# Blocks of 10, 12 and 8 key tiles, and the factor of the softmax spread by another engine

**Trace summary.** How to read it: one execution, slowest core, us unless ns; L and a number is a source line. 1 busy time by engine, 2 the same in 40 slices (tenths; PEclk the granted TensorE clock), 3 DMA queues, 4 the chain that set the end, 5 groups by cost and what they waited for, 6 DMA issues and landing times.

```text
span 1003.9 us, 36328 instructions
## 1 busy us (share of the span) xinstructions
PE 947.2 (94%) x15619; PEld 681.7 (68%) x15619; DVE 753.9 (75%) x2013; ACT 583.5 (58%) x1556; POOL 199.6 (20%) x127
## 2 busy tenths in 40 slices
PE   4999999999999999999999999999999899588998
PEld 3777766777677776677676677777666575354886
DVE  5577657777777777767777777877789979756995
ACT  4265646664666466546656565556567655523874
POOL 5212202220222012201221121112111100001697
PEclk9999989999999999999999999999999989589999
DMA  8211211031112111211121111112111122950591
GB/s 214 91 45 44 33 46 44 4 74 44 45 44 34 45 44 46 32 44 44 46 32 44 44 52 27 44 45 57 21 44 45 23 77 86 306 190 1 170 357 49
DMA packets 85681, 69.73 MB, mean 69 GB/s; under 512 B 55424, under 2 KB 75792, under 8 KB 82064
## 3 DMA queue, kind: packets, MB, share of 16 engines
q1 hardware_dynamic: 85520, 67.42, 22.4%
HBM read 67.14 MB, written 0.26 MB: 67 GB/s over the span
## 4 chain that ended last, share of the span: by engine, by line
PE 77%; DVE 10%; POOL 4%; issue 4%; ACT 2%; SPq 1%; DMA 1%; POOLq 0%; DVEq 0%; ACTq 0%
PE bank_k L461 13%; PE bank_v L456 13%; PE bank_k L456 13%; PE bank_v L461 11%; PE bank_o L521 9%; PE bank_s L488 8%; POOL expert_lo L938 4%; DVE probT L1000 3%; DVE prob L989 3%; PE bank_s L710 2%; ACT prob L784 1%; PE bank_a L499 1%; PE bank_t L480 1%; PE bank_t L488 1%; DMA raw<-in_ctx_rest 1%
## 5 line engine op out<-in xcount | busy, mean ns | idle before, releaser
L784 ACT ACTIVATE prob<-prob,neg_max 128x384 f32<-128x384 f32 (+2 forms) x576 | 330.1, 576 | 253.4 <-DVE neg_max L1016 253.4
L989 DVE CUSTOM_DVE_ANT_0 prob<-bank_s,mask_sb,neg_max 128x384 f32<-128x384 f32 (+2 forms) x288 | 155.7, 578 | 174.8 <-PE bank_t L488 125.3
L911 POOL TENSOR_TENSOR c_lo<-raw,c_hi 128x512 fp32r<-128x512 f32 (+1 forms) x100 | 128.9, 1291 | 638.4 <-ACT c_hi L749 638.4
L1000 DVE STREAM_TRANSPOSE probT<-prob 128x1536 f32<-128x1536 f32 (+2 forms) x144 | 234.4, 1628 | 3.3 <-ACT prob L784 1.1
L989 DVE CUSTOM_DVE_ANT_0 prob<-bank_t,mask_sb,neg_max 128x384 f32<-128x384 f32 (+2 forms) x288 | 155.0, 575 | 0.0
L521 PEld LDWEIGHTS bank_o<-probT,v_ring 128*32 128x32 f32 x6272 | 95.3, 112 | 48.9 <-issue 41.0
L488 PE MATMUL bank_s<-k_ring,q_sb 32*32 32x384 f32 (+1 forms) x2048 | 112.4, 485 | 11.1 <-DVE nm_raw L989 5.6
L488 PE MATMUL bank_t<-k_ring,q_sb 32*32 32x384 f32 (+1 forms) x2048 | 115.6, 487 | 0.0
L521 PE MATMUL bank_o<-probT,v_ring 128*32 128x64 f32 x6272 | 107.5, 224 | 8.2 <-issue 5.9
L784 ACT ACTIVATION_READ_ACCUMULATOR prob<-prob,neg_max 128x1 f32 x576 | 109.0, 189 | 0.0
L456 PE MATMUL bank_k<-c_hi,wk_hi 128*128 128x512 f32 (+1 forms) x200 | 81.1, 405 | 14.9 <-POOL c_lo L911 14.9
(11 more groups left out here) (233 smaller groups left out, 1456.5 us busy)
## 6 DMA issues: line engine op xcount, KB each, us to landing
raw<-in_ctx_rest SPq DMA_DIRECT2D x24, 1024.0 KB, 5.0
expert<-in_wg SPq DMA_DIRECT2D x16, 512.0 KB, 5.1
expert<-in_wu SPq DMA_DIRECT2D x16, 512.0 KB, 6.2
expert<-in_wd SPq DMA_DIRECT2D x16, 512.0 KB, 7.5
mask_sb<-in_mask SPq DMA_DIRECT2D x112, 48.0 KB, 2.3
wk_nat<-in_wkT SPq DMA_DIRECT2D x4, 256.0 KB, 6.5
wv_nat<-in_wvT SPq DMA_DIRECT2D x1, 1024.0 KB, 5.5
wq_nat<-in_wq SPq DMA_DIRECT2D x4, 256.0 KB, 7.3
```

The costliest lines, as they stand in the source:

```text
L784: nc.scalar.activation(held, held, ACT.Exp, bias=neg_max[s % 2][:, n:n + 1], scale=-1.0, accum_out=row_sum[s % 2][:, n:n + 1]).then_inc(pr ...
L911: nc.gpsimd.tensor_tensor(c_lo[c % 2][:, cc, 0:w], raw[c % 2][:, cc, 0:w], c_hi[c % 2][:, cc, 0:w].bitcast(F32), ALU.subtract)\
L989: nc.vector.tensor_tensor_reduce(out=prob[u % PROB_SLOTS][:, r, 0:w], in0=ps_head[r][:, 0:w], in1=mask_sb[:, t, 0:w], scale=-1.0, scalar=n ...
L1000: nc.vector.transpose(probT[p % 2][:, :, 0:tiles_of(s), Q * (u % 2):Q * (u % 2 + 1)], prob[u % PROB_SLOTS][:, :, 0:cols_of(s)] .rearrange( ...
```

**Timings so far.**

- time, median of 3: 1005.69 us (1004.17 to 1005.93)
- profiled execution: 1005.6 us, span 1003.9 us
- TensorE busy: 947.2 us (94%)
- VectorE busy: 753.9 us (75%)
- ScalarE busy: 583.5 us (58%)
- GpSimd busy: 199.6 us (20%), its subtraction of 128x512 takes 1,291 ns
- chain that ended last: PE 77%, DVE 10%, POOL 4%, issue 4%
- granted TensorE clock: 0.974 mean; 0.83 in 800 to 820 us, 0.50 in 860 to 880 us

**Reference program.**

```python
# x: 128 x 512, ctx: 12544 x 512, 16 heads of 32; linear with 8-bit weights for wq and wo
q = w8a8(layernorm(x), wq, bq)
k = ctx @ wk.T + bk
v = ctx @ wv.T + bv
s = q @ k.T / sqrt(32) + mask          # per head, 128 x 12544
x = x + w8a8(softmax(s) @ v, wo, bo)
x = x + gated_linear_attention(layernorm(x))   # 8 heads, one chunk of 128
x = x + mixture_of_experts(layernorm(x))       # 16 experts, top 2
```

**Change tried.** The blocks become 10, six times 12, and twice 8 tiles, so the first begins after 13 groups instead of 9 and scores in three pieces (chunks of 256, 512, 512 keys). The places of the key ring and the order of the groups follow, and a block's third chunk has its first key group one place earlier. The factor is spread by GpSimd over the 32 columns of each head, and TensorE turns it with four transposes, after the apply step of a block's first pair. The division by the softmax sum is done behind the last transposition, on VectorE, without a turn on TensorE. The experts' first seven loads all wait for the last apply step, and the third chunk is loaded ahead of `wo`.

```diff
-K_PIECES = 13
+K_PIECES = 12
...
 def chunks_of(s):
-    return (0, 1) if s == 0 else (23, 24) if s == BLOCKS - 1 else (3 * s - 1, 3 * s, 3 * s + 1)
+    return tuple(range(3 * s, 3 * s + 3)) if s < BLOCKS - 2 else tuple(range(NB - 2 * (BLOCKS - s), NB - 2 * (BLOCKS - s) + 2))
...
+for _s in range(BLOCKS - 2):
     _a, _b, _c = chunks_of(_s)
-    GROUPS += [(_a, k) for k in range(8)] + [(_b, k) for k in (0, 1, 4, 5, 6, 7)] + [(_c, k) for k in (0, 1)]\
-        + [(_b, 2), (_b, 3)] + [(_c, k) for k in (4, 5, 6, 7, 2, 3)]
+    GROUPS += [(_a, k) for k in range(parts_of(_a))] + [(_b, k) for k in (0, 1, 4, 5, 6)] + [(_c, 0), (_b, 7)]\
+        + [(_c, 1), (_b, 2), (_b, 3)] + [(_c, k) for k in (4, 5, 6, 7, 2, 3)]
+_a, _b = chunks_of(BLOCKS - 2)
+GROUPS += [(_a, k) for k in range(8)] + [(_b, k) for k in (0, 1, 4, 5, 6, 7, 2, 3)]
...
+SPLITS = {}
+for _c in range(2, NB):
+    for _k in range(CC):
+        _late = block_of(_c) < BLOCKS - 2 and _c == chunks_of(block_of(_c))[-1]
+        SPLITS.setdefault(first_group(_c) - (4, 3, 2, 2)[_k] if _late else first_group(_c) - 5 + _k, []).append((_c, _k))
...
 def groups_at(p):
 
     s, q = p // PAIRS, p % PAIRS
-    if s == 0:
-        return 9 + (5 * q + 1) // 2
-    if s < BLOCKS - 2:
-        return 29 + 24 * (s - 1) + 3 * q
+    if s < BLOCKS - 3:
+        return 13 + 24 * s + 3 * q
+    if s == BLOCKS - 3:
+        return 157 + (0, 3, 6, 8, 10, 12, 15, 17)[q]
     if s == BLOCKS - 2:
-        return 173 + (0, 3, 6, 8, 10, 12, 14, 16)[q]
+        return 176 + (0, 2, 4, 6, 8, 10, 12, 13)[q]
     return 190 + (0, 2, 4, 5, 6, 7, 8, 8)[q]
...
+            load_ctx(2)
             sp.dma_start(wo_nat[:, :, :], wo).then_inc(wo_landed, 16)
...
-            sp.wait_ge(applied, PAIRS * (BLOCKS - 1))
-            for e in range(2):
-                load_expert(e)
             sp.wait_ge(projected, ALL_GROUPS)
...
-            sp.wait_ge(scored, HEADS * ALL_UNITS)
-            for e in range(2, 4):
-                load_expert(e)
             sp.wait_ge(applied, ALL_PAIRS)
-            for e in range(4, EXPERT_SLOTS):
+            for e in range(EXPERT_SLOTS):
                 load_expert(e)
...
             def turn_factor(s):
-                pe.wait_ge(factor_ready, s + 1)
+
+                pe.wait_ge(factor_spread, NT * (s + 1))
                 if s >= 1:
                     pe.wait_ge(scaled, 2 * s)
-                turn_columns(factor, bank["a"]).then_inc(factor_turned, 1)
+                for g in range(G):
+                    tr = nc.tensor.transpose(bank["a"][:, g * T:(g + 1) * T],
+                                             spread[:, g, :, :].rearrange("p r d -> p (r d)"), ident[:, :])
+                tr.then_inc(factor_turned, 1)
...
                 score(2 * p)
-                if p % PAIRS == 0 and p > 0:
-                    turn_factor(p // PAIRS - 1)
                 for n in todo[0:1]:
                     project(n, 0)
                     project(n, 1)
                 score(2 * p + 1)
                 if p >= 2:
                     apply(p - 2)
+                if p % PAIRS == 0 and p > 0:
+                    turn_factor(p // PAIRS - 1)
...
+            apply(ALL_PAIRS - 2)
             turn_factor(BLOCKS - 1)
-            for p in range(ALL_PAIRS - 2, ALL_PAIRS):
-                apply(p)
+            apply(ALL_PAIRS - 1)
...
-            pe.wait_ge(inv_ready, 1)
-            turn_columns(inv_l, bank["s1"]).then_inc(inv_turned, 1)
...
+            def spread_factor(s):
+
+                pool.wait_ge(factor_ready, s + 1)
+                for tile in range(NT):
+                    rows = slice(Q * tile, Q * (tile + 1))
+                    per_head = factor[rows, :].rearrange("p (g t r) -> p g t r", g=G, t=NT)[:, :, tile, :]
+                    nc.gpsimd.tensor_copy(spread[rows, :, :, :], per_head.unsqueeze(3).to_broadcast([Q, G, HEADS, D]))\
+                      .then_inc(factor_spread, 1)
+
             for c in range(1, NB):
+                if c > chunks_of(1)[-1] and c == chunks_of(block_of(c))[0]:
+                    spread_factor(block_of(c) - 2)
                 split(c)
+            for s in range(BLOCKS - 2, BLOCKS):
+                spread_factor(s)
...
                 mask_unit(2 * p)
                 if p >= 1:
                     turn(2 * p - 2)
+                mask_unit(2 * p + 1)
                 if q == 0 and s >= 1:
                     rescale(s - 1)
-                mask_unit(2 * p + 1)
                 if q == 1 and s >= 1:
+                    fold_sums(s - 1)
                     fold(s - 1)
...
-            nc.vector.tensor_tensor(flat, flat, bank["s1"][:, :], ALU.mult).then_inc(o_ready, 1)
+            for tile in range(NT):
+                rows = slice(Q * tile, Q * (tile + 1))
+                sums = bank["s0"][rows, 0:COLUMNS].rearrange("p (g t r) -> p g t r", g=G, t=NT)[:, :, tile, :]
+                ins = nc.vector.reciprocal(inv_l[rows, :].rearrange("p (g r) -> p g r", g=G), sums)
+            link(ins)
             dve.wait_ge(pe_done, 1)
-            link(nc.vector.tensor_tensor(t0[:, :], bank["t0"][:, :], bv_b[:, :], ALU.add))
+            link(nc.vector.tensor_tensor(t0[:, :].rearrange("p (h d) -> p h d", h=H),
+                                         bank["t0"][:, :].rearrange("p (h d) -> p h d", h=H),
+                                         inv_l[:, :].unsqueeze(2).to_broadcast([P, H, D]), ALU.mult))
+            link(nc.vector.tensor_tensor(t0[:, :], t0[:, :], bv_b[:, :], ALU.add))
```

More of the change, by code:

```diff
@@ L54 @@
 EXPERT_SLOTS = 7
-RING = {(0, 0): (0, 1), (0, 1): (2, 1), (0, 2): (4, 1), (0, 3): (6, 1),
[7 rows of a table removed]
+RING = {(0, 0): (0, 1), (0, 1): (3, 1), (0, 2): (6, 1), (0, 3): (9, 1),
[7 rows of a table added]
         (8, 0): (0, 1), (8, 1): (2, 1), (8, 2): (0, 1), (8, 3): (2, 1)}
@@ L78, in chunks_of @@
 def chunks_of(s):
-    return (0, 1) if s == 0 else (23, 24) if s == BLOCKS - 1 else (3 * s - 1, 3 * s, 3 * s + 1)
+    return tuple(range(3 * s, 3 * s + 3)) if s < BLOCKS - 2 else tuple(range(NB - 2 * (BLOCKS - s), NB - 2 * (BLOCKS - s) + 2))
 def block_of(c):
-    return 0 if c < 2 else min((c + 1) // 3, BLOCKS - 1)
+    return min(c // 3, BLOCKS - 2) if c < NB - 2 else BLOCKS - 1
 def cols_of(s):
@@ L95, in tiles_before @@
     return 0 if c == 0 else 2 + 4 * (c - 1)
-GROUPS = [(0, k) for k in range(6)] + [(1, k) for k in (0, 1, 4, 5, 6, 7, 2, 3)]
-for _s in range(1, BLOCKS - 1):
+GROUPS = []
+for _s in range(BLOCKS - 2):
     _a, _b, _c = chunks_of(_s)
-    GROUPS += [(_a, k) for k in range(8)] + [(_b, k) for k in (0, 1, 4, 5, 6, 7)] + [(_c, k) for k in (0, 1)]\
-        + [(_b, 2), (_b, 3)] + [(_c, k) for k in (4, 5, 6, 7, 2, 3)]
+    GROUPS += [(_a, k) for k in range(parts_of(_a))] + [(_b, k) for k in (0, 1, 4, 5, 6)] + [(_c, 0), (_b, 7)]\
+        + [(_c, 1), (_b, 2), (_b, 3)] + [(_c, k) for k in (4, 5, 6, 7, 2, 3)]
+_a, _b = chunks_of(BLOCKS - 2)
+GROUPS += [(_a, k) for k in range(8)] + [(_b, k) for k in (0, 1, 4, 5, 6, 7, 2, 3)]
 _a, _b = chunks_of(BLOCKS - 1)
@@ L168, in perceiver_kernel @@
         K_AT = CTX_AT + 32 * KiB
-        WO_AT = K_AT + 2 * KiB * K_PIECES
+        WO_AT = K_AT + 2 * KiB * K_PIECES + 2 * KiB
         V_AT = WO_AT + 8 * KiB
@@ L184, in perceiver_kernel @@
         drop = at(BASE + 5376, "drop", [P, COLUMNS])
-        inv_l = at(BASE + 5632, "inv_l", [P, COLUMNS])
+        inv_l = at(BASE + 5632, "inv_l", [P, H])
         neg_max = [at(BASE + 5888 + 256 * i, f"neg_max{i}", [P, COLUMNS]) for i in range(2)]
@@ L207, in perceiver_kernel @@
         mask_sb = at(M_AT, "mask_sb", [P, NT, COLS])
+        spread = at(K_AT + 2 * KiB * K_PIECES, "spread", [P, G, HEADS, D])
         q_sb = at(Q_AT, "q_sb", [P, G, T])
@@ L310, in perceiver_kernel @@
         factor_ready = sem("factor_ready")
+        factor_spread = sem("factor_spread")
         factor_turned = sem("factor_turned")
@@ L317, in perceiver_kernel @@
         inv_ready = sem("inv_ready")
-        inv_turned = sem("inv_turned")
         o_ready = sem("o_ready")
@@ L476, in score @@
                         if s == 0:
-                            for c, off in ((0, 0), (1, width_of(0))):
-                                n = width_of(c) // Q
+                            for c in chunks:
+                                n, off = width_of(c) // Q, Q * tiles_before(c)
                                 keys = k_ring[rows, piece_of(c, g), 0:P * n].rearrange("p (j k) -> p j k", j=n)
@@ L562, in _ @@
             mm.then_inc(q_made, 1)
-            project(8, 0)
-            project(8, 1)
+            for n in range(8, groups_at(0)):
+                project(n, 0)
+                project(n, 1)
             pe.wait_ge(q_ready, 1)
@@ L608, in _ @@
             pe.wait_ge(wo_kept, 2)
-            pe.wait_ge(o_ready, 1)
+            pe.wait_ge(folded, BLOCKS)
             for g in range(G):
@@ L770, in evict_and_split @@
                 evict(n)
-                for c in range(2, NB):
-                    if 0 <= n - first_group(c) + 5 < CC:
```

(21 more changed lines are left out.)

**Predicted.** TensorE was taken to set the pace from 41 us, VectorE to limit the seventh twelve-tile and last blocks; 10 + 4 + 9 - 5 - 6 - 21 - 3 - 4 = -16 us gave 990 us, range 980 to 1000.

**After the run.** Change in run time: -0.72%.

The changed kernel takes 999.26 us (median of four, 997.34 to 999.33) against 1005.81 us (1004.17 to 1008.57): ratio 0.9928, 95% interval 0.9902 to 0.9953. The profiled execution spans 996.3 us at a mean granted clock of 0.983.

The account below looks back on a forecast made before the run.

Parts of the forecast that it names:

- the first block's scores: First block, three pieces instead of two: 512 more score matmuls at 20 ns each add 10 us.
- the new turn of the softmax factor and its place: Block heads: four transposes replace small matmuls, -6 us; last block no longer waits 3.4 us for its factor, -3.
- the end: Kernel end: second turn and one result pass go, expert loads stop competing, factor wait partly stays: -4 us.
- The turned factor: Turning the factor: 1.57 us of small matmuls becomes some 0.6 with four transposes, -6 us.
- The four copies that spread the factor: GpSimd behind the apply step: four operations like its 1.29 us subtraction need 5.2 of about 6 us; little waiting.
- The way to 1023 us: Slower case: GpSimd's spread takes twice 5.2 us, TensorE and VectorE stand 5 us at seven heads; slower given 0.06.
- The eight-tile block: Seventh block, now eight tiles, runs at the last block's VectorE pace, about 64 us: -21 us.
- The last block: Last block loses the 3.4 us that its factor waited: -3 us.
- the expert loads: At the end, expert loads no longer compete with the last matmuls; part of the end's -4 us.
- The key tile's wait: Seven block heads waited 5.4 us in all for a just-evicted key tile; new order has it one group earlier: -5.
- 4 of values: First block: four more tiles of values add about 4 us.
- 9 for three more projection groups: Three more projection groups lie ahead of the seventh block: +9 us.

**Why the prediction was wrong.**

The forecast was 990 us (980 to 1000), 16 us faster. The kernel came to 999.3, which is 6.5 us faster, inside the range but at its edge and less than half the change. Two steps missed by much, in opposite directions: the price of the first block's scores was taken 15 us too low, and the gain of the new turn of the softmax factor and its place about 9 us too low (9 us forecast, and 18 measured when both were put back, 999.3 against 981.2). Other terms of the blocks lacked 6 us more, and the end gave 2 us more: -16 + 15 - 9 + 6 - 2 = -6 us. That the time still fell inside the range is luck, since the errors partly cancel.

**The main cause of the outcome.** Two effects work against each other. Spreading the factor on GpSimd and turning it with four transposes, with the new places at the heads and the shorter end, makes the kernel 26 us faster: with the old blocks kept and only these parts new it took 981.2 us, against 1007.6 us for the kernel before beside it. The new blocks take 18 us of that back (999.3 against 981.2 us), and nearly all of this is the order of the score matmuls in the first block, which now has ten key tiles in three pieces: with the same matmuls, but the loop over the four quarters of the queries inside that over the three pieces, the kernel took 982.7 us.

**The first block's scores: mis-sized.** This step put the added score matmuls at 10 us. It took 20 ns a matmul from the old block, where each 32x32 position of the array got two pieces in a row, and added 512 of them. Measured: the scores went from 20.83 to 45.75 us, so 24.9 us more. With three pieces in a row at one position each matmul cost 29.8 ns; interleaved over the four positions, 18.6 ns. The price per matmul was a property of the order, not of the instruction alone, and three pieces in the old loop changed the order.

**The turned factor: right sign, a third of its size.** Before, 128 small matmuls turned the factor at each of eight block heads and once at the end; the step priced this by its own row, 1.57 us against an estimated 0.6 for four transposes (measured 0.66), -6 us, and took 3 us more for the wait at the last block. Putting back the 128 small matmuls alone made the kernel 20.3 us slower (1001.5 against 981.2 us; 22.5 between the two profiled spans). Their own length explains 7.3 of that (0.91 us at eight heads). Another 9.7 us are seven gaps in the middle of the 128 matmuls, and at three heads the clock lay at 1.2 GHz for about 10 us in all, which costs up to half of that where TensorE sets the pace. Together 7.3 + 9.7 + at most 5 = 22 us. The same shows in single blocks: where a block of the kernel before has neither a gap nor half clock it takes 0.91 us more than the same block with the transposes (97.26 against 96.35 us), and where it has a gap of 1.27 us and 3.4 us at half clock it takes 4.0 more (100.37 against 96.34). In all, the kernel before had the half clock for 17.0 us at three heads: 12 x 0.28 x 2 + 11 x 0.16 x 2 + 12 x 0.28 x 2. I had read the 0.83 at the last head and did not put it in the sum. With the transposes the same windows show 1.00. What makes the clock fall was not isolated: between 45 and 830 us the half clock came in each of the three traces with small matmuls and not in four of the five with transposes, but one stretch ended before its head's turn began. What stops TensorE inside the turn was not isolated either, but the traces point at its instructions: each of the gaps inside the turn, in all three kernels with small matmuls, ended 1.24 to 1.47 us after a packet of the instruction queue had landed. The Trainium skill (Runtime: NRT & Kernel Launch, Instruction fetch mechanics) describes instructions that are fetched in blocks of 256 and a fetch that is mostly hidden; the packets here, one to 254 to 257 of TensorE's instructions, agree with the first, and in front of these gaps the fetch would not be hidden.

**The place of the turn: no clear gain.** With the small matmuls kept, the new place behind the apply step (1001.5 us) and the old one (999.3 us) have overlapping intervals. The 3.4 us wait for the factor and 7 us more at half clock are traded for 7 us more of gaps.

**GpSimd: quicker than taken.** The four copies that spread the factor were put at 5.2 us, by a subtraction of 1.29 us. A copy takes 607 ns, the four 2.6 us, and TensorE waits for them by more than a rounding only at the end (1.71 us). The way to 1023 us, a GpSimd twice as slow as that, did not come.

**The eight-tile block and the end: sizes about right, one reason wrong.** Making the last block but one eight tiles was to give -21 us; measured is -19.6 (67.20 against 86.76 us), of which 17.8 stay when the heads are the same (67.20 against 85.04). The last block was to lose 3 us of waiting and lost 5.5. The end was put at -4 and gave -5.8 us (128.8 against 134.6), but not by the expert loads: with these put back to their old places the kernel took 997.2 us, no different, and its tail 128.8 us. The gap of 3.4 us for which they were blamed ended 1.44 us after an instruction packet, like those in the turns.

**The key tile's wait: right.** A twelve-tile block takes 95.5 us with the new order of groups and 96.3 with the old one and the same heads; the difference of 0.86 us is about the 0.78 us wait that the kernel before had at seven heads.

**The blocks as such: an even trade at best.** The forecast counted 10 us of scores, 4 of values, 9 for three more projection groups, -5 for the key tile and -21 for the eight-tile block, -3 in all. With 24.9 in place of 10 this would be +12; measured is +18. Part of the other 6 us is that the eight-tile block gives 17.8 and not 21, and that the block before it, which lost five of its 24 groups, takes 85.7 us (738.48 less 652.81), where 95.5 less 5 x 2.9 us is 81; the old block with 17 groups took 85.0. With the first block's pieces interleaved (982.7 us, ratio 0.9758) or merged to two (979.1 us, 0.9724), the new blocks stand level with the old ones (981.2 us, 0.9748): the intervals overlap. What the eight-tile block saves is spent again on the larger first block.

**What to carry to other kernels.**

Where small matmuls are packed in 32x32 positions of the array, let consecutive ones go to different positions: the same 1536 matmuls cost 28.6 us so ordered and 45.8 us with six in a row at one. Price a burst of tiny matmuls not by its own row but by what lies inside and around it, the gaps named "issue", the instruction packets and the granted clock of the next ten microseconds: here 128 of them in 1.57 us cost over 2 us a head where their row promised 0.9 to gain. And when one change holds several, time the parts separately: a gain of 26 us was hidden behind a loss of 18.

**What the runs showed of the hardware.**

- Matmuls of 64 and 128 columns at 32x32 positions, in fp32: 20.3 ns each with four in a row at one position, 29.8 ns with six in a row, 18.6 ns when the position changes with every piece. With 64 and 256 columns, four in a row, 26.7 ns.
- A burst of 128 matmuls of 32x32 stopped in its middle for 0.9 to 1.9 us in seven of nine turns (9.7 us in all) when it stood behind an apply step, and for 0.6 to 1.8 us in one or two of nine in its old place. Every such gap ended 1.24 to 1.47 us after the end of a 16 KB packet of queue q8, which has one packet to 254 to 257 of TensorE's instructions.
- TensorE's clock was granted at 1.2 GHz for 3.4 us at three of eight heads in the run with small matmuls behind the apply step, and for 17 us in all at three heads with them in the old place. With transposes instead, three traces with the new blocks have a mean of 1.00 from 45 us to 830 us, as has the one with the old blocks; the fifth has one stretch of 3.4 us in its first block.
- A GpSimd copy of 32 partitions x 512 from a broadcast source takes 607 ns, a subtraction of 128 x 512 1,292 ns.
